# Two queues for the first keys, the mask as columns, and keys spread straight from PSUM, in the opening of a three-layer attention kernel

### What does this kernel compute?

```python
q = relu(einsum('bsd,de->bse', queries, Wq) + bq)
k = relu(einsum('bsd,de->bse', keys, Wk) + bk)
v = relu(einsum('bsd,de->bse', values, Wv) + bv)
# split into 16 heads
scores = einsum('bhqd,bhkd->bhqk', q_, k_) / sqrt(dh)
m = attention_mask[:, None, :, None].astype(bool)
scores = where(m, scores, 1e-09)
a = softmax(scores, axis=-1)
o = einsum('bhqk,bhkd->bhqd', a, v_)          # heads put together again
x = o + queries
x = (x - mean(x)) * rsqrt(var(x) + EPS) * gamma + beta
# then: x = layernorm(x + self_attention(x))
#       x = layernorm(x + attention(queries from x, keys and values from ctx))
#       x = layernorm(x + (relu(x @ ff_w1 + b1) @ ff_w2 + b2))
```

### Which lines change?

- `first_k` and `first_q` are each cut into rows 0 to 63 and 64 to 127. SyncE's queue carries the lower halves and ScalarE's the upper ones, the keys' half first on each.
- The first value weights move from ScalarE's queue to SyncE's, behind the first transfer of turned inputs.
- The mask has no transfer of its own: it lies in `first_k` as 8 more columns, one row per query. The mask matmul's operands change places: the barred queries are the broadcast stationary side, and a bf16 identity moves.
- The first keys are no longer taken to SBUF and multiplied by `own_head`. Four operations, one for each head column, read them from PSUM, add a bias that is the key bias for the head's own rows and a huge negative number for others, and apply ReLU.
- 23 warm-up matmuls stand before the first keys in place of 28.

```diff
--- before.py
+++ after.py
@@ -44,7 +44,8 @@
 C_BV = C_B1 + FCH
 C_G = C_BV + ATTN - 1
 C_B = C_G + ATTN
-COLS = C_B + ATTN
+C_MASK = C_B + ATTN
+COLS = C_MASK + TILES
 
 
 
...
@@ -100,11 +103,10 @@
         w_1 = sb("w_1", [P, FF])
         w_2 = sb("w_2", [P, FCH, D])
         wide = sb("wide_rows", [P, ROWS, D])
-        mask_i = sb("mask_i", [TILES, P], I32)
-
-
-        lay_masks = sb("lay_masks", [P, P], BF16)
-        tile_of = sb("tile_of", [P, TILES], BF16)
+
+
+        barred_queries = sb("barred_queries", [P, TILES], BF16)
+        short_ident = sb("short_ident", [P, P], BF16)
         b_v_out = sb("b_v_out", [P, ATTN - 1, D])
         lay_bias = sb("lay_bias", [P, P])
 
...
@@ -325,7 +327,7 @@
         def wait_spread(engine, n):
 
             if n == 0:
-                engine.wait_ge(first_spread, 1)
+                engine.wait_ge(first_spread, OWN)
             else:
                 engine.wait_ge(k_spread, n)
 
@@ -392,9 +394,10 @@
                         sp.dma_start(Vx[e * S:(e + 1) * S, g.slot, b, e, :, :], Vn[b * S:(b + 1) * S, g.par, e, :, :])\
                             .then_inc(v_moved[g.par], 16)
 
-            sp.dma_start(first_q[:, :], a["first_q"]).then_inc(first_q_loaded, 16)
-            sp.dma_start(mask_i[:, :], a["mask"].rearrange("(t q) -> t q", q=P)).then_inc(mask_loaded, 16)
+            sp.dma_start(first_k[0:S, :], a["first_k"][0:S, :]).then_inc(first_k_loaded, 16)
+            sp.dma_start(first_q[0:S, :], a["first_q"][0:S, :]).then_inc(first_q_loaded, 16)
             load_turned(0)
+            sp.dma_start(w_v0[:, :], a["weights"][:, 0:D]).then_inc(w_v0_loaded, 16)
             load_turned(1)
             load_turned(2)
             load_x(0)
@@ -434,7 +437,7 @@
 
             def project_keys(g):
                 if g.n == 0:
-                    pe.wait_ge(first_k_loaded, 16)
+                    pe.wait_ge(first_k_loaded, 32)
                 elif g.layer == 0:
                     pe.wait_ge(turned_loaded[LOAD_OF[g.tile]], 16)
                 else:
@@ -454,14 +457,14 @@
             def project_queries(g):
 
                 if g.n == 0:
-                    pe.wait_ge(first_q_loaded, 16)
+                    pe.wait_ge(first_q_loaded, 32)
                 last = nc.tensor.matmul(q_at(g), w_of(g, 1), q_in(g), start=True, stop=g.layer > 0)
                 if g.layer == 0:
                     if g.n == 0:
                         pe.wait_ge(mask_laid, 1)
-                        pe.wait_ge(tile_of_set, 1)
-                    last = nc.tensor.matmul(q_at(g), tile_of[:, g.tile:g.tile + 1].to_broadcast([P, P]), lay_masks[:, :],
-                                            start=False, stop=True)
+                        pe.wait_ge(short_ident_set, 1)
+                    last = nc.tensor.matmul(q_at(g), barred_queries[:, g.tile:g.tile + 1].to_broadcast([P, P]),
+                                            short_ident[:, :], start=False, stop=True)
                 if g.n < 3:
                     last.then_inc(first_queries, 1)
 
@@ -624,7 +627,7 @@
                                      one[:, :].to_broadcast([P, P]), start=True, stop=True)
 
             pe.wait_ge(one_set, 1)
-            warm_up(28)
+            warm_up(23)
             project_keys(Tile(0))
             warm_up(3)
             project_queries(Tile(0))
@@ -828,13 +831,13 @@
                         last.then_inc(last_half_ready, 1)
                 last.then_inc(hid_ready, 1)
 
-            act.dma_start(first_k[:, :], a["first_k"]).then_inc(first_k_loaded, 16)
-            act.dma_start(w_v0[:, :], a["weights"][:, 0:D]).then_inc(w_v0_loaded, 16)
+            act.dma_start(first_k[S:P, :], a["first_k"][S:P, :]).then_inc(first_k_loaded, 16)
+            act.dma_start(first_q[S:P, :], a["first_q"][S:P, :]).then_inc(first_q_loaded, 16)
             act.wait_ge(lay_zeroed, 1)
             act.dma_start(lay_bias[0:1, :], a["b_v0"].rearrange("(a n) -> a n", a=1)).then_inc(b_v_loaded, 16)
             act.wait_ge(consts_set, 1)
             nc.scalar.activation(table_loaded[:, :], neg_half[:, :], ACT.Exp)
-            act.wait_ge(first_k_loaded, 16)
+            act.wait_ge(first_k_loaded, 32)
             take_queries(Tile(0))
             take_keys(Tile(1))
             take_queries(Tile(1))
@@ -991,24 +994,33 @@
                 nc.vector.scalar_tensor_tensor(state[:, f, :], fn.scaled[:, f % SLOTS, :], fn.rstd[:, slot:slot + 1],
                                                wide[:, R_B + ATTN, :], ALU.mult, ALU.add).then_inc(fn.out_ready, 1)
 
-            def take_first_keys():
+            def bar_foreign_heads():
+
+                dve.wait_ge(own_set, 1)
+                nc.vector.tensor_scalar(barred[:, :], own_head[:, :], 1.0, -MASKED, ALU.subtract, ALU.mult)\
+                    .then_inc(heads_barred, 1)
+
+            def bias_own_heads():
+
+                dve.wait_ge(heads_barred, 1)
+                dve.wait_ge(first_k_loaded, 32)
+                nc.vector.scalar_tensor_tensor(own_bias[:, :], own_head[:, :], b_k(0), barred[:, :], ALU.mult, ALU.add)\
+                    .then_inc(own_bias_set, 1)
+
+            def spread_first_keys():
+
                 dve.wait_ge(first_keys, 1)
-                dve.wait_ge(first_k_loaded, 16)
-                nc.vector.tensor_scalar(KT[:, 0, :], k_at(Tile(0)), b_k(0), 0.0, ALU.add, ALU.max)\
-                    .then_inc(first_taken, 1)
-
-            def spread_first_keys():
-                dve.wait_ge(first_taken, 1)
-                dve.wait_ge(own_set, 1)
-                keys = KT[:, 0, :].rearrange("p (b k) -> p b k", k=S).unsqueeze(2).to_broadcast([P, 2, OWN, S])
-                own = own_head[:, :].unsqueeze(1).unsqueeze(3).to_broadcast([P, 2, OWN, S])
-                nc.vector.tensor_tensor(Kx[:, 0, :, :, :], keys, own, ALU.mult).then_inc(first_spread, 1)
+                dve.wait_ge(own_bias_set, 1)
+                keys = k_at(Tile(0)).rearrange("p (b k) -> p b k", k=S)
+                for h in range(OWN):
+                    nc.vector.tensor_scalar(Kx[:, 0, :, h, :], keys, own_bias[:, h:h + 1], 0.0, ALU.add, ALU.max)\
+                        .then_inc(first_spread, 1)
 
             def lay_mask():
-                dve.wait_ge(mask_loaded, 16)
-                dve.wait_ge(lay_zeroed, 2)
-                nc.vector.tensor_scalar(lay_masks[0:TILES, :], mask_i[:, :], 0.0, MASKED, ALU.is_equal, ALU.mult)\
-                    .then_inc(mask_laid, 1)
+
+                dve.wait_ge(first_k_loaded, 32)
+                nc.vector.tensor_scalar(barred_queries[:, :], cols[:, C_MASK:C_MASK + TILES].bitcast(I32), 0.0, MASKED,
+                                        ALU.is_equal, ALU.mult).then_inc(mask_laid, 1)
 
             nc.vector.memset(ot_bank[:, 0:2 * P], 0.0).then_inc(ot_zeroed, 1)
             nc.vector.memset(Vx[:, :, :, :, :, :].rearrange("p s b e v c -> p (s b e v c)"), 0.0)\
@@ -1021,8 +1033,9 @@
             dve.wait_ge(heads_set, 1)
             nc.vector.tensor_reduce(own_head[:, :], head_of[:, :].rearrange("p (r h) -> p h r", h=OWN),
                                     AX.X, ALU.add).then_inc(own_set, 1)
+            bar_foreign_heads()
+            bias_own_heads()
             lay_mask()
-            take_first_keys()
             spread_first_keys()
             for i in range(0, G):
                 maxima(Tile(i))
@@ -1167,7 +1180,6 @@
             nc.gpsimd.memset(ident[:, :], 0.0).then_inc(consts_set, 1)
             nc.gpsimd.memset(head_of[:, :], 1.0).then_inc(consts_set, 1)
             nc.gpsimd.memset(lay_bias[:, :], 0.0).then_inc(lay_zeroed, 1)
-            nc.gpsimd.memset(lay_masks[:, :], 0.0).then_inc(lay_zeroed, 1)
             pool.wait_ge(consts_set, 3)
             nc.gpsimd.affine_select(out=ident[:, :], in_=ident[:, :], compare_op=ALU.not_equal, fill=1.0,
                                     base=0, pattern=[[-1, P]], channel_multiplier=1).then_inc(ident_set, 1)
@@ -1177,7 +1189,7 @@
             nc.gpsimd.affine_select(out=head_of[:, :], in_=head_of[:, :], compare_op=ALU.is_ge, fill=0.0,
                                     base=DH - 1, pattern=[[DH, H]], channel_multiplier=-1).then_inc(heads_set, 1)
             pool.wait_ge(ident_set, 1)
-            nc.gpsimd.tensor_copy(tile_of[:, :], ident[:, 0:TILES]).then_inc(tile_of_set, 1)
+            nc.gpsimd.tensor_copy(short_ident[:, :], ident[:, :]).then_inc(short_ident_set, 1)
             pool.wait_ge(own_set, 1)
             spread_keys(Tile(1))
             spread_keys(Tile(2))
@@ -1228,14 +1240,14 @@
     wide = np.concatenate([v[b + "o"] for _, b in kinds[1:]] + [v[L1 + "ff_b2"]] + [v[b] for _, b in norms] +
                           [v[g] for g, _ in norms])
     x, ctx = (v[name].reshape(CORES, B * S, D) for name in ("x", "ctx_1024"))
-    mask = v["mask_BxS2_ik0"].reshape(CORES, B * S)
+    mask = np.ascontiguousarray(v["mask_BxS2_ik0"].reshape(CORES, TILES, P).transpose(0, 2, 1)).view(np.float32)
```

(12 more changed lines are left out.)

### What did one profiled run look like?

How to read it: one execution, slowest core, us unless ns; L and a number is a source line. 1 busy time by engine, 2 the same in 40 slices (tenths; PEclk the granted TensorE clock), 3 DMA queues, 4 the chain that set the end, 5 groups by cost and what they waited for, 6 DMA issues and landing times.

```text
span 113.0 us, 4992 instructions; the slowest of 8 cores (112.4 to 113.0 us)
## 1 busy us (share of the span) xinstructions
PE 106.8 (95%) x1800; PEld 89.4 (79%) x1800; DVE 98.7 (87%) x251; ACT 81.1 (72%) x242; POOL 80.9 (72%) x193
## 2 busy tenths in 40 slices
PE   6999999999999999999999999999999999999930
PEld 6867797779877888778887778877779789999930
DVE  5266998999899999999999999999999974979991
ACT  1339857688888988789787797777885867688800
POOL 5008317579988898888988889888898424998851
PEclk9999999999999999999999999999999999999997
DMA  2887532213123141110111111111111000000021
GB/s 53 172 243 169 203 82 62 53 31 113 32 49 93 25 113 25 26 25 20 29 22 32 20 29 20 25 25 20 26 25 30 15 0 6 0 26 23 23 70 46
DMA packets 9929, 5.94 MB, mean 53 GB/s; under 512 B 7081, under 2 KB 9010, under 8 KB 9906
## 3 DMA queue, kind: packets, MB, share of 16 engines
q1 hardware_dynamic: 9616, 5.43, 19.6%
q10 hardware_dynamic: 290, 0.21, 0.6%
HBM read 3.55 MB, written 0.52 MB: 36 GB/s over the span
## 4 chain that ended last, share of the span: by engine, by line
PE 79%; DVE 8%; POOL 4%; DMA 3%; issue 3%; POOLq 1%; ACT 0%; DVEq 0%; ACTq 0%
PE pt_bank L503 21%; PE score_banks L491 14%; PE ot_bank L524 12%; PE proj_bank L473 5%; PE proj_bank L458 4%; PE tail_bank L538 4%; PE ot_bank L549 3%; DMA with_w_k<-first_k 3%; PE proj_bank L450 3%; PE tail_bank L558 3%; DVE f_scaled L983 2%; DVE f_stats L967 2%; PE proj_bank L592 2%; PE proj_bank L422 2%; DVE f_z L962 1%
## 5 line engine op out<-in xcount | busy, mean ns | idle before, releaser
L903 DVE TENSOR_REDUCE row_max<-score_banks 128x16 f32<-128x1024 f32 x24 | 29.4, 1224 | 3.2 <-PE score_banks L491 2.8
L911 DVE TENSOR_TENSOR shifted<-score_banks,row_max 128x512 f32<-128x512 f32 x48 | 30.9, 686 | 0.8
L1118 POOL TENSOR_TENSOR Kx<-KT,own_head 128x256 f32<-128x256 f32 x34 | 20.7, 612 | 13.1 <-ACT KT L737 13.1
L777 ACT ACTIVATE PT<-pt_bank 128x512 f32<-128x512 f32 x48 | 29.2, 608 | 1.2 <-PE pt_bank L503 1.1
L503 PE MATMUL pt_bank<-ident,shifted 128*128 128x128 f32 x192 | 29.7, 277 | 0.0
L503 PEld LDWEIGHTS pt_bank<-ident,shifted 128*128 128x128 f32 x192 | 21.5, 141 | 1.4 <-DVE shifted L911 0.2
L788 ACT ACTIVATE OT<-ot_bank 128x256 f32<-128x256 f32 x24 | 9.2, 383 | 13.8 <-PE ot_bank L524 13.5
L524 PEld LDWEIGHTS ot_bank<-PT,Vx 128*18 128x18 f32 x768 | 12.0, 114 | 8.8 <-DMA Vx<-Vn 6.9
L491 PE MATMUL score_banks<-Kx,QT 32*64 32x256 f32 x384 | 16.6, 398 | 0.5 <-ACT QT L750 0.2
L524 PE MATMUL ot_bank<-PT,Vx 128*18 128x64 f32 x768 | 15.8, 223 | 0.0
L1128 POOL TENSOR_TENSOR a_rstd<-a_var_eps,neg_half 128x1 f32<-128x1 f32 x24 | 13.6, 567 | 2.0
(11 more groups left out here) (131 smaller groups left out, 222.1 us busy)
## 6 DMA issues: line engine op xcount, KB each, us to landing
Vx<-Vn SPq DMA_DIRECT2D x84, 18.0 KB, 1.8
wide_rows<-wide SPq DMA_DIRECT2D x1, 704.0 KB, 10.7
xcT<-turned SPq DMA_DIRECT2D x1, 512.0 KB, 9.4
state<-x SPq DMA_DIRECT2D x2, 256.0 KB, 6.4
w<-weights SPq DMA_DIRECT2D x2, 256.0 KB, 3.1
out<-state SPq DMA_DIRECT2D x8, 64.0 KB, 1.5
w_kqv<-weights SPq DMA_DIRECT2D x2, 192.0 KB, 3.2
xcT<-turned SPq DMA_DIRECT2D x1, 256.0 KB, 6.0
```

Of the source, the lines that this page charges most:

```text
L777: nc.scalar.activation(PT[:, g.par, h, :, :].rearrange("p c q -> p (c q)"), pt_bank[:, :], ACT.Exp, scale=SCALE).then_inc(pt_ready[h], 1)
L903: nc.vector.tensor_reduce(row_max[:, g.par, :, :].rearrange("p g (r h) -> p (g r) h", h=OWN), every, AX.X, ALU.max).then_inc(max_ready, 1)
L911: nc.vector.tensor_tensor(shifted[:, g.par, h, :, :].rearrange("p (r h) k -> p r h k", h=OWN), scores(h), top.to_broadcast([P, 2, OWN, S]) ...
L1118: last = nc.gpsimd.tensor_tensor(Kx[:, g.par, b, :, :], keys, own, ALU.mult)
```

### How long did it take before?

| | before |
|---|---|
| time, median of 2 runs | 115.37 us (114.78 to 115.96) |
| the profiled execution's own time | 114.8 us |
| its span, slowest core | 113.0 us |
| TensorE matmul busy | 95% |
| VectorE busy | 87% |
| ScalarE / GpSimd busy | 72% / 72% |
| share of the last-ending chain on TensorE | 79% |
| TensorE idle, 20 to 100 us | 0.19 us |

### What was expected?

TensorE was taken to bound the kernel, never resting long between 20 and 100 us, so only that stretch's start could move: 0.45 us earlier, less 0.1 to 0.4 given back, 0.2 gained, about 115.1 us, range 114.3 to 115.9.

### Faster or slower?

Run time went up by 2.0%.

The changed kernel took 117.38 us (median of 11 runs, 116.69 to 118.14); beside it the kernel before took 114.93 us (10 runs, 114.61 to 115.96). The ratio is 1.020 with a 95% interval of 1.0163 to 1.0236: 2.45 us slower by the medians, where a gain of 0.2 was forecast. The medians are of all runs; the ratios leave out executions in which a die ran slower than the other or which took over 1.5% more than the fastest of their kernel. The profiled execution of the changed kernel took 116.46 us, less than any of the 11 runs: their slowest cores had spans of 114.7 to 116.3 us, its own 114.6.

A forecast was written before the change was run, and what follows sets the result against it.

The forecast's parts named there:

- the one on the queries: Opening chain before the first scores: keys land 0.3 to 0.6 us earlier, queries follow at 0.38; no term for later queries.
- the one on TensorE's speed: Opening matmuls: if TensorE speeds up at the same moment as before, query matmuls moved earlier run slow, costing up to 0.3 us.
- The rival that came true: Opening: 23 warm-ups leave TensorE idle before the keys, slow through first queries and scores, turned inputs late; 116.2 us, no separate chance.
- The spread: VectorE's spreading of the first keys: four operations from PSUM at 0.35 each, 1.40 us instead of 1.08, ending level with queries.
- The turned inputs: Second transfer of turned inputs, 6.0 us from issue to landing: if it lands no earlier, TensorE waits and the gain is lost.

### Why was the prediction wrong?

**Main cause.** The change leaves TensorE without work before it has become fast, and it then stays slow for longer. It does so twice: five warm-ups fewer let it rest ahead of the keys, and the queries' later landing lets it rest ahead of those. The slow stretch is the time at the start in which a matmul takes up to twice as long as later. In the profiled execution six of eight cores rested 0.36 to 0.92 us in the slow stretch, ahead of the keys (two cores) or of the queries (four), and then ran at half speed until about 9 to 10 us: the first scores took 1.16 us instead of 0.69, and their spans were 113.9 to 114.6 us against 112.3 and 112.7 on the two cores that had become fast before they rested. With 28 warm-ups ahead of the keys and 9 ahead of the queries, in place of 23 and 3, the changed kernel came from 117.38 to 115.81 us, and the kernel before with nothing changed but 23 warm-ups for 28 went from 114.86 to 116.51. What is left, 0.95 us by the medians (115.81 against 114.86) and 0.6 by the ratio of 1.0055, goes with later queries: on the slowest core their matmuls waited for the transfer until 6.03 us, where 5.22 was the latest start in the kernel before. No run took that part apart further.

Two runs separate the transfers from the rest of the change. The mask columns and the new spread with the old transfers and 28 warm-ups took 114.83 us; with the new transfers and the same 28 warm-ups it was 116.27. So the transfers cost 1.4 us by the medians (1.0 by the ratios) where they were to bring 0.45, and the five warm-ups taken away cost the other 1.1.

**The step that failed first** is the one on the queries, a term left at nothing. The prediction took 0.3 to 0.6 us of earlier keys as the gain of the chain, and let the queries follow at the same distance. The later key half took 2.5 to 3.5 us where the whole had taken 2.9 to 3.5, so the key matmuls started earlier on most cores but on the latest at 4.30 instead of 4.37. The lower half of the queries was issued at 1.43 instead of 0.79 and took 3.1 to 4.2 us, so the query matmuls started at up to 5.71 where 5.22 was the latest start in the kernel before. The scores need both, and they wait for the later one. The profile before had the whole transfer at 3.3 us from its issue; from 1.43 that gives about 4.7, which would still have been early enough. The half took up to 0.9 us longer than that, and the prediction had no term for it.

**The step that cost most** is the one on TensorE's speed. The prediction read that the first key matmuls took 0.80 and a later pair 0.39, that TensorE was therefore slow early on, and that its speed might rise at the same moment as before; with that moment held fixed it priced the matter at up to 0.3 us, and took off 0.1 to 0.4 in its sum without saying where the rest of that comes from. The slow stretch was read rightly, but its end isn't fixed: it moved from about 4 to 5.6 us to about 9 to 10 us on the cores that rested. On one of them the time between the first and the second scores was 1.17 us longer than on a core that had become fast (4.79 against 3.62).

**The rival that came true** was named: only 23 warm-ups leave TensorE idle before the keys and slow through the first scores, 116.2 us. That was half of the mechanism, 1.2 us short of the 117.38 that was measured, but well priced for what it covered: the kernel before with 23 warm-ups took 116.51. It was given too little weight (a range that ended at 115.9), and the rest ahead of the queries was not seen beside the one ahead of the keys.

**The spread** in four operations from PSUM was forecast at 1.40 us and level with the queries; it took 1.12 and ended 1.45 us before them on the slowest core (5.38 against 6.83). The mask's move and the new spread alone gave 114.83 us, no difference.

**The turned inputs** were named as a place where the gain could be lost. In the changed kernel's slowest core nothing waited for them, because everything else was later still. With the mask and the spread alone, one core that was early (first scores at 5.69 us) waited 0.75 us for them and gained nothing, its span 113.0 us; another, at 5.75, had no such wait and 112.2. So the limit exists, and it doesn't meet every early core.

**The clock.** The Trainium skill, "TensorE: Matmul & The Clock Gate", section "Part 1: The HAM clock gate", says that TensorE's clock is held at half rate until the array has been active for some time, and that the interval looked at runs freely and doesn't start with the kernel. The rows agree: a warm-up of 128 columns took 106 ns in the slow stretch of the changed kernel's slowest core (0.53 us for five), which is 1.2 columns per ns, and the mask matmul of the same 128 columns 0.06 us later on; and the cores of one execution became fast anywhere from about 4 to 5.6 us in the kernel before, though all began at 0.94 or 0.95.

### What carries over to other kernels?

Until TensorE has become fast, keep it fed to the last transfer that it must wait for, not only to the first. Price a rest of even half a microsecond there at 1 to 2 us, as most cores that had one lost about that here, and cut warm-ups only if the slowest core of many executions still has no rest. When one transfer is moved ahead of another, put the landing of the one moved back into the sum as well; operands that meet in one matmul are worth the later of the two. In a kernel timed by its slowest core look at all cores: in the profiled execution two were as fast as ever and six were not.

### What did the runs show of the hardware?

- The granted clock in the profile doesn't show the slow stretch. Busy times and granted clock (PEclk) of the changed kernel's core 0:

```profile
core 0: us, PE busy (x) PEld busy (x) DVE busy (x) ACT busy (x) POOL busy (x), PEclk, DMA share, GB/s
...
5.40:8.90 3.50, 3.44 (x28) 2.37 (x29) 0.75 (x1) 0.37 (x1) 0.00 (x0) 1.00 0.97 203
8.90:12.00 3.10, 3.10 (x36) 2.76 (x34) 1.76 (x3) 2.27 (x9) 1.25 (x3) 1.00 0.87 231
```

  It reads 1.00 in both, while in the first the same matmuls take up to twice as long (0.43 us for a pair of query matmuls at 8.77, 0.22 at 10.52). Of the two levels, 1.2 and 2.4 GHz, the durations fit the lower until about 10 us. Nor do the cores' mean clocks sort them: 1.000 stands beside spans of 112.3 and of 114.3 us. The durations of a form that recurs are what to read.
- Two halves of one transfer, of equal size, issued within 0.06 us of each other from two queues, landed 1.7 us apart (2.3 and 4.0 us on core 0; lower half 3.1 to 4.2 over the cores, upper 2.3 to 2.8). The lower one has the transfer of turned inputs issued behind it on its queue, the upper one only a row of 0.5 KB. Whether that is the reason wasn't tried. In the changed kernel with 28 and 9 warm-ups one lower half took 4.6 us.
- In the kernel before, five warm-up matmuls fewer, 0.54 us of TensorE's time, cost 1.65 us at the end.
- A rest in the slow stretch prolongs it mostly, but not always. With 28 warm-ups two cores of the changed kernel rested 0.59 and 0.42 us while slow, after unbroken work to 4.97 and 5.61 us, and were fast at once or within 0.3 us; with 23, in either kernel, all ten cores that rested in the slow stretch (0.36 to 0.92 us) stayed slow through their first scores.
